# First token routing, deferred attention contexts and block placement in a fused attention and mixture-of-experts kernel

**Profiler page.** The page is one execution under the profiler, slowest core; times in us unless marked ns, Lnnn a source line. Parts: engine busy times, 40 slices in busy tenths (PEclk is TensorE's granted clock), DMA queues, the critical chain, the costliest instruction groups (busy, mean ns, idle before and its releaser), DMA issues. The chain is left out here.

```text
span 409.1 us, 8861 instructions
## 1 busy us (share of the span) xinstructions
PE 318.9 (78%) x2892; PEld 220.1 (54%) x2892; DVE 280.5 (69%) x603; ACT 206.1 (50%) x336; POOL 211.4 (52%) x164
## 2 busy tenths in 40 slices
PE   1676888778797887119877799997999999999810
PEld 0455667566575665014554466654666666666610
DVE  4463989889897968894744378995556665666610
ACT  4257677849776967203342346542444444454400
POOL 6044947747592943532306545566556456555331
PEclk9959999989998999757988899998999999999985
DMA  7957266654847287911203332333333232334210
GB/s 245 256 185 175 102 192 167 196 154 162 201 156 203 92 194 279 318 44 35 79 2 74 58 52 40 67 44 59 48 62 48 46 51 41 51 60 54 27 17 0
DMA packets 29253, 44.35 MB, mean 108 GB/s; under 512 B 6592, under 2 KB 23104, under 8 KB 28832
## 3 DMA queue, kind: packets, MB, share of 16 engines
q1 hardware_dynamic: 21728, 34.38, 28.3%
q0 software_dynamic: 7488, 9.48, 14.6%
HBM read 29.06 MB, written 9.37 MB: 94 GB/s over the span
## 5 line engine op out<-in xcount | busy, mean ns | idle before, releaser
L773 PE MATMUL ps<-ffn_w_hi,xn 128*128 x312 | 101.8, 388 | 1.3 <-ACT xn L586 1.3
L727 POOL DMA_INDIRECT out<-y_out,scatter_rows x39 | 62.7, 1608 | 74.7 <-issue 29.1
L773 PE MATMUL ps<-ffn_w_hi,region_w 128*128 x312 | 61.9, 286 | 0.8 <-DVE region_w L1518 0.8
L773 PE MATMUL ps<-ffn_w_lo,xn 128*128 x156 | 60.6, 388 | 0.0
L644 POOL TENSOR_TENSOR ffn_w_lo<-region_w,ffn_w_hi 128x1024 f16<-128x1024 f32 (+1 forms) x24 | 51.5, 2149 | 13.3 <-ACT region_w L444 13.0
L717 POOL DMA_INDIRECT region_x<-token_rows,gather_rows x39 | 40.8, 1047 | 23.6 <-DVE gather_rows L1431 12.4
L773 PEld LDWEIGHTS ps<-ffn_w_hi,xn 128*128 128x128 f16 x312 | 31.3, 100 | 36.2 <-issue 5.0
L1500 DVE SCALAR_TENSOR_TENSOR region_w<-ps,region_a 128x512 f32<-128x512 f32 x78 | 50.3, 686 | 0.0
L592 ACT ACTIVATE y_out<-region_w,slot_gate 128x256 f32<-128x256 f32 x39 | 19.8, 508 | 59.4 <-DVE region_w L1518 45.0
L580 ACT ACTIVATE region_w<-ps 128x512 f16<-128x512 f32 x39 | 23.2, 594 | 47.1 <-PE ps L1013 47.0
L773 PE MATMUL ps<-ffn_w_lo,region_w 128*128 x156 | 44.6, 286 | 0.0
(11 more groups left out here) (167 smaller groups left out, 694.0 us busy)
## 6 DMA issues: line engine op xcount, KB each, us to landing
region_w<-in_wffn SPq DMA_DIRECT2D x24, 512.0 KB, 4.3
region_a<-region_q SPq DMA_DIRECT2D x48, 128.0 KB, 3.4
region_a<-in_bffn SPq DMA_DIRECT2D x2, 1920.0 KB, 8.2
region_a<-in_y SPq DMA_DIRECT2D x8, 256.0 KB, 3.7
out<-region_x SPq DMA_DIRECT2D x8, 256.0 KB, 4.9
token_rows<-x2h SPq DMA_DIRECT2D x8, 256.0 KB, 2.2
region_x<-in_x SPq DMA_DIRECT2D x1, 1792.0 KB, 12.7
region_a<-in_bffn SPq DMA_DIRECT2D x1, 1280.0 KB, 9.0
```

The costliest lines, as they stand in the source:

```text
L727: pool.indirect_dma_start(out_flat[0:known, :], bass.IndirectOffsetOnAxis(ap=idx_s[:, i:i + 1], axis=0), yo[q][:, :], None, bounds_check=k ...
L773: mm = pe.matmul(dst, left(a, k), right(c, k), start=(n == 0), stop=(n == 3 * kts - 1))
```

**Old kernel.**

| what | value |
|---|---|
| median of 3 runs | 411.66 us (410.21 to 412.82) |
| the profiled execution | 410.97 us, span 409.1 us |
| TensorE (PE) busy | 318.9 us, 78% |
| VectorE (DVE) busy | 280.5 us, 69% |
| ScalarE (ACT) busy | 206.1 us, 50% |
| GpSimd (POOL) busy | 211.4 us, 52% |

**Reference program.**

```python
def _layernorm(x, axis=-1, eps=1e-05):
    m = jnp.mean(x, axis=axis, keepdims=True)
    v = jnp.var(x, axis=axis, keepdims=True)
    return (x - m) / jnp.sqrt(v + eps)

# attention: B, T, D = 8, 256, 256; H = 8 heads of 32; context of 256 rows; causal
q = _heads(x @ Wq.T + bq); k = _heads(y @ Wk.T + bk); v = _heads(y @ Wv.T + bv)
logits = jnp.einsum('bhqd,bhkd->bhqk', q, k) * scale + causal
ctx = jnp.einsum('bhqk,bhkd->bhqd', jax.nn.softmax(logits, axis=-1), v)
out = ctx.transpose(0, 2, 1, 3).reshape(x.shape[0], Tq, D) @ Wo.T + bo

# ffn: 2048 tokens, E = 8 experts, the best K = 2 of each token, DFF = 512
topv, topi = jax.lax.top_k(xt @ Wg.T, K)
w = jax.nn.softmax(topv, axis=-1)
comb = jnp.einsum('tke,tk->te', jax.nn.one_hot(topi, E, dtype=x.dtype), w)
g = jnp.einsum('th,efh->etf', xt, W1) + b1[:, None, :]
v = jnp.einsum('th,efh->etf', xt, W2) + b2[:, None, :]
h = jax.nn.silu(g) * v
eo = jnp.einsum('etf,ehf->eth', h, W3) + b3[:, None, :]
out = jnp.einsum('eth,te->th', eo, comb)

x = x + jnp.tanh(g_xattn[0]) * xattn(_layernorm(x), ctx_1024, ...)
x = x + jnp.tanh(g_ffn[0]) * ffn(_layernorm(x), ...)
```

**Patch.** The logits of batch 5 are taken and the first routing is started directly behind the last row maxima; the denominators and contexts of batch 6's second head group, and the output projection of batch 6, move behind the routing, which needs three PSUM banks to hold undivided contexts at once. The ranks are turned into bases (`tile_base`) ahead of the gate weights. Two weight subtractions on GpSimd move from before the gathers to behind the first two of them. Among the first blocks the router's transposes and products of batches 6 and 7 are spaced apart, the first `add_rows` goes ahead of the last `x2_low`, the second routing is placed one to three blocks earlier, and the last block is taken out of the loop with another order, its `y_mul` alternating between two PSUM banks from block 20 on. The diff, cut to its core (`y_out` reads the bank that `y_mul` wrote, and semaphore counts of the gate weights and bases are exchanged):

```diff
@@ -224,9 +224,9 @@
         rout = ps[:, 7, :]
         rout16 = rout.bitcast(F16)
         gvp = [[ps[:, 3, :], ps[:, 4, :]], [ps[:, 5, :], turn]]
-        hTp = pa
-        xTp = uden_bank.bitcast(F16)
-        yp = pb[:, 0:D]
+        hTp = uden_bank
+        xTp = pa.bitcast(F16)
...
@@ -275,7 +275,9 @@
 
         def uden(b, g):
 
-            return pa if final(b) and g == 1 else uden_bank
+            if g == 1 and isinstance(b, int) and b >= B - 2:
+                return pb if final(b) else pa
+            return uden_bank
 
         def attn_out(b):
 
@@ -537,24 +539,19 @@
                 if has(b - 2):
                     x2_turn_out(b - 2)
                 if has(b):
-                    if not final(b):
-                        split_chunk(b, 1)
+                    split_chunk(b, 1)
                     shift_out(b, 1)
-                if final(b):
-                    expo(b, 0)
                 if has(b + 1):
                     qk_high(0, b + 1)
-                if has(b - 1):
+                if has(b - 1) and not final(b):
                     ctx_high(b - 1, 1)
                 if has(b + 1):
                     qk_high(1, b + 1)
                 if has(b):
-                    if not final(b):
-                        expo(b, 0)
-                    expo(b, 1)
+                    expo(b, 0)
                     if final(b):
                         gate_exp(0)
-                        split_chunk(b, 1)
+                    expo(b, 1)
                     split_chunk(b, 2)
                 if has(b + 2):
                     x_high(b + 2)
@@ -591,33 +588,35 @@
...
             turn_out(1, 1)
+            ctx_high(B - 1, 0)
             ctx_high(B - 1, 1)
             silu(0)
-            x2_high(B - 2)
             h_high(0, 0)
             turn_out(2, 0)
             silu(1)
-
-            for i in range(2, BLOCKS):
+            x2_high(B - 2)
+
+            for i in range(2, BLOCKS - 1):
                 h_high(i - 1, (i - 1) % 2)
-                if i == 4:
-                    x2_high(B - 1)
-                if i + 1 < BLOCKS:
-                    turn_out(i + 1, (i + 1) % 2)
+                turn_out(i + 1, (i + 1) % 2)
                 silu(i)
                 if i == 3:
                     x2_turn_out(B - 2)
-                if i == 6:
+                    x2_high(B - 1)
+                if i == 5:
                     x2_turn_out(B - 1)
                 if i == LATE_TOP + 1:
                     gate_exp(1)
                 gate(i - 2, i % 2, (i - 2) % 4)
-            h_high(BLOCKS - 1, (BLOCKS - 1) % 2)
-            gate(BLOCKS - 2, (BLOCKS - 2) % 2, (BLOCKS - 2) % 4)
-            gate(BLOCKS - 1, (BLOCKS - 1) % 2, (BLOCKS - 1) % 4)
+            h_high(LAST - 1, (LAST - 1) % 2)
+            gate(LAST - 2, LAST % 2, (LAST - 2) % 4)
+            silu(LAST)
+            gate(LAST - 1, (LAST - 1) % 2, (LAST - 1) % 4)
+            h_high(LAST, LAST % 2)
+            gate(LAST, LAST % 2, LAST % 4)
 
 
         @block.gpsimd
@@ -673,15 +672,13 @@
...
-                        w_low(b, 1)
+                if has(b) and not final(b):
+                    w_low(b, 1)
                     add_bo(b)
                 if has(b + 2):
                     rstd(b + 2, var1, ve1, rs1, rstd1)
                 if has(b - 1) and not final(b):
                     rstd(b - 1, var2, ve2, rs2, rstd2)
-                if final(b):
-                    w_low(b, 1)
                 if has(b + 2):
                     x_low(b + 2)
                 if has(b - 1) and not final(b):
@@ -730,34 +727,35 @@
                                         compute_op=ALU.add).then_inc(added, 16)
 
             combine(0)
-            w_low(B - 1, 2)
             pool.wait_ge(rows_stored, 16 * EARLY_B)
             pool.wait_ge(gates_stored[0], 16)
             pool.wait_ge(base_stored, 16 * EARLY_B)
             pool.wait_ge(idx_done, 4)
-            for i in range(4):
-                gather(i, i)
+            gather(0, 0)
+            gather(1, 1)
+            w_low(B - 1, 1)
+            w_low(B - 1, 2)
+            gather(2, 2)
+            gather(3, 3)
+            add_bo(B - 1)
+            gather(4, 0)
             rstd(B - 2, var2, ve2, rs2, rstd2)
+            gather(5, 1)
             x2_low(B - 2)
-            gather(4, 0)
-            gather(5, 1)
+            gather(6, 2)
             rstd(B - 1, var2, ve2, rs2, rstd2)
+            add_rows(0, 0)
             x2_low(B - 1)
 
-            for i in range(EARLY - 6):
+            for i in range(1, BLOCKS):
                 add_rows(i, i % 2)
-                gather(i + 6, (i + 6) % 4)
-            combine(1)
-            add_rows(EARLY - 6, (EARLY - 6) % 2)
-            add_rows(EARLY - 5, (EARLY - 5) % 2)
-            pool.wait_ge(rows_stored, 16 * B)
-            pool.wait_ge(gates_stored[1], 16)
-            pool.wait_ge(base_stored, 16 * B)
-            pool.wait_ge(idx_done, 8)
-            gather(EARLY, EARLY % 4)
-            gather(EARLY + 1, (EARLY + 1) % 4)
-            for i in range(EARLY - 4, BLOCKS):
-                add_rows(i, i % 2)
+                if i == LATE_TOP + 1:
+                    combine(1)
+                if i + 6 == EARLY:
+                    pool.wait_ge(rows_stored, 16 * B)
+                    pool.wait_ge(gates_stored[1], 16)
+                    pool.wait_ge(base_stored, 16 * B)
+                    pool.wait_ge(idx_done, 8)
                 if i + 6 < BLOCKS:
                     gather(i + 6, (i + 6) % 4)
             pool.wait_ge(added, 16 * BLOCKS)
@@ -840,7 +838,12 @@
 
                 pe.wait_ge(exp_done, b * HG + g + 1)
                 if final(b) and g == 1:
+                    pe.wait_ge(mrow_done, B * HG - 1)
+                    pe.wait_ge(k_st, B)
+                elif g == 1 and isinstance(b, int) and b == B - 2:
                     pe.wait_ge(v_done, B)
+                elif final(b):
+                    pe.wait_ge(umul_done, (B - 2) * HG + 1)
                 elif begun(b * HG + g):
                     pe.wait_ge(umul_done, b * HG + g)
                 for tk, w, col in ((0, T, 0), (1, P, P)):
@@ -939,10 +942,6 @@
                     pe.wait_ge(shift_in[1], (b + 1) * 16)
                     pe.wait_ge(exp_done, b * HG + 1)
                     scores_t(b, 1, q)
-                if final(b):
-                    o_mul(b - 1)
-                if final(b - 1):
-                    r_mul(b - 2)
                 if has(b + 1):
                     v_mul(b + 1)
 
@@ -1035,42 +1037,45 @@
...
             pe.wait_ge(idx_done, 4)
             loaded = load_offsets(0)
             turn_in(0, 0, 1)
             turn_in(1, 1, 1)
+            o_mul(B - 2)
+            pe.wait_ge(wlo_done, WC * B - 1)
             gv_mul(0, 0, at[0])
+            gv_mul(1, 1, at[1])
             o_mul(B - 1)
-            gv_mul(1, 1, at[1])
             turn_h(0)
             turn_in(2, 2, 1)
-            for i in range(2, BLOCKS):
+            for i in range(2, BLOCKS - 1):
                 gv_mul(i, i % 2, at[i])
+                if i == 4:
+                    r_mul(B - 2)
+                if i == 6:
+                    r_mul(B - 1)
                 if i + 1 == loaded:
                     if loaded == EARLY:
                         pe.wait_ge(idx_done, 8)
                     if loaded < BLOCKS:
                         loaded = load_offsets(loaded)
                 turn_h(i - 1)
-                if i + 1 < BLOCKS:
-                    turn_in(i + 1, (i + 1) % 4, (i + 1) // 4 + 1)
-                if i == 2:
+                turn_in(i + 1, (i + 1) % 4, (i + 1) // 4 + 1)
+                if i == 3:
                     r_turn(B - 2)
-                if i == 3:
-                    r_mul(B - 2)
-                if i == 5:
-                    r_turn(B - 1)
-                if i == 6:
-                    r_mul(B - 1)
-                if i == LATE_TOP + 2:
+                if i == LATE_TOP + 1:
                     tile_ranks(1)
                 if i == LATE_TABLE:
                     token_table(1)
                 y_mul(i - 2, i % 2, at.pop(i - 2))
-            turn_h(BLOCKS - 1)
-            y_mul(BLOCKS - 2, (BLOCKS - 2) % 2, at[BLOCKS - 2])
-            y_mul(BLOCKS - 1, (BLOCKS - 1) % 2, at[BLOCKS - 1])
+                if i == 4:
+                    r_turn(B - 1)
+            turn_h(LAST - 1)
+            y_mul(LAST - 2, LAST % 2, at[LAST - 2])
+            gv_mul(LAST, LAST % 2, at[LAST])
+            y_mul(LAST - 1, (LAST - 1) % 2, at[LAST - 1])
+            turn_h(LAST)
+            y_mul(LAST, LAST % 2, at[LAST])
 
 
         @block.vector
@@ -1440,6 +1446,9 @@
                     x_turn_out(b + 1)
                 if has(b):
                     maxima(b, 1)
+                if final(b):
+                    logit_out(b - 2)
+                    return
                 if has(b - 1):
                     denominators(b - 1, 1)
                     context_low(b - 1, 0)
@@ -1450,8 +1459,6 @@
```

(113 more changed lines are left out.)

**After the run.** New time over old: 0.9751, so faster.

| | kernel before | changed kernel |
|---|---|---|
| median | 411.67 us (410.21 to 412.82) | 400.82 us (400.63 to 401.69) |
| ratio | 1 | 0.9751, 95% interval 0.9703 to 0.9800 |
| span of the profiled execution | 409.1 us | 398.8 us |

A forecast was written before the change was run, and what follows sets the result against it. The prediction took two chains to set the end: the first routing and, mainly, the serial output additions. 409.1 - 1 (routing) - 12 (additions) - 1 (tail) = 395 us span, plus 2 to 2.5: 397.5 us, range 391 to 404.

The forecast's parts named there:

- The main cause: Output additions: each waits for the one before to land, 4.83 us each; starting them earlier gives about 12 us.
- all blocks hang on the chain: Block stage: every block depends on the serial additions, 183.58 us over 38 steps; the mechanism was not spelled out further.
- the new seam between attention and blocks: Routing before the blocks: moved subtractions give back about 3 us, gate weights and batch 6's projection cost; net about 1 us.
- the second addition starts near 209 us: GpSimd, first addition ahead of the last x2_low: first addition near 203, second near 209 instead of 221, about 12 us earlier.
- the chain's pace hardly changes: Output additions: the spacing of 4.83 us each stays about the same, so no gain was counted for it.
- the new order of the last block: Tail of the kernel: the reordered last block gives at most 1 us, entered in the sum as 1 us.
- TensorE's 4.8 us of waits for x2T: TensorE in the first blocks: two waits, 4.8 us together, disappear, so TensorE can follow the earlier additions; no separate gain.
- TensorE at a lower clock: First blocks: TensorE, not the additions, might set the pace; the reason given for a time above the range.
- gathers come sooner: Blocks: gathers 6 and 17 come sooner, helping TensorE follow; no size given.
- 2 to 2.5 us lie between span and time: Whole kernel: measured time exceeds the profiled span by 2 to 2.5 us, added to the 395 us span.
- The slower outcome: GpSimd: second x2_low still holds until the old moment, additions keep their place, seam adds 2 to 3 us: 414 us; chance 0.03.

**Why the prediction held, and where it missed.**

The prediction was 397.5 us, between 391 and 404; 400.82 was measured, so it held, with 3.3 us too much gain.

The main cause is the one it named. Each addition to the output waits until the one before has landed, at best 4.64 us a step on average, and a row of 39 of them ends the kernel. The change starts the second addition 7.5 us sooner (220.94 to 213.42 us) and takes 2.8 us of holes out of the 37 steps behind it; together 10.3 us, which is the whole difference of the spans (409.1 to 398.8). This is a comparison of two executions: in another one, with the same instructions up to there as the old kernel, the second addition started at 218.05 us. With only the first addition and one gather moved ahead of the last `x2_low`, the operation of GpSimd that had to wait for ScalarE, the old kernel fell from 408.33 to 402.08 us (ratio 0.9856); with the addition behind it again in the new kernel and `x2_high`, the ScalarE operation it waits for, one block later, the gather still early, it lost more than half of its gain (ratio 0.9898 against 0.9751). The prediction said only that all blocks hang on the chain; the traces show how. In the old kernel the third block's scaled result waits 4.59 us for a buffer until the first addition has landed; TensorE stood 2.67 us for a gather issued behind that addition, and ran at a granted clock of 0.50 for 3 us.

Point by point:

- That the new seam between attention and blocks (routing, contexts, PSUM banks, weight subtractions) gives 1 us net: missed, though small. The routing's scan and cast did give back 3.1 us (1.66 to 0.36 and 2.04 to 0.27 us), and the first gather started 2.6 us sooner (177.72 against 180.29 us). But the two weight subtractions now stall the context subtraction of batch 6, which took 3.89 us instead of 0.48, and the output projection behind it waits 2.1 us for it and takes 2.5 us, at a granted clock of 0.50. The first products of block 0 were read out at 191.38 us against 190.77, those of block 3 at 206.20 against 204.03, later and not earlier. With the old seam and only the blocks' order changed, the kernel took 397.79 us against 408.33 of before, ratio 0.9729: a gain no smaller than that of the whole change, within intervals of half a per cent each way. The step that failed counted the stall as removed where it was moved. The Trainium skill, page "GPSIMD Engine Reference", section "Key points", says that GpSimd shares its SBUF interfaces with VectorE and contends with VectorE instructions that have two SBUF inputs or run in a two-port mode. The traces agree: the scan and the context subtraction, each with two SBUF inputs, took 1.66 and 3.89 us beside a subtraction, while a reciprocal out of PSUM that overlapped a subtraction for its last 0.7 us kept its 1.75 us. The cast, with one input, took 2.04 us beside a subtraction too; whether it ran in a two-port mode no trace here shows.
- That the second addition starts near 209 us, 12 us earlier: the mechanism was right and the size was off. It started at 213.42, 7.5 us earlier; the first stood at 206.88, not near 203. The first gate was ready 2.6 us later (205.17 against 202.56 us), and the inverse root of batch 7's variance stands ahead of the addition on GpSimd and waited for VectorE until 205.97 us. Both come with the new seam: with the old one and the new order of the blocks, the first two additions started at 203.61 and 208.85 us, where they were forecast. The step to the second was 6.5 us where 6 were allowed.
- That the chain's pace hardly changes: the mean went from 4.83 to 4.75 us, 2.8 us in all, where nothing was counted; so the total came near the forecast in part by two errors of opposite sign. The gain lies between the ninth and the 16th addition (32.6 us instead of 36.4), where the second routing had left holes. With the chain started late in the new kernel the mean was 4.64 us. TensorE's own pace is as good as that: where nothing holds it, the gates of the changed kernel are 4.56 us apart, so a faster chain would soon meet TensorE.
- That the new order of the last block gives up to 1 us, counted in full in the sum: not seen. The last four steps took 18.3 us instead of 16.7. In the four traces of kernels with the new order they took 17.8 to 18.3 us, in the four with the old order 16.7 to 17.1, so it rather costs about 1 us. No run changed it alone.
- That TensorE's 4.8 us of waits for x2T only help it to follow: too low. Taking them out alone, by placing the router's products one block later, gave a ratio of 0.9801 (404.19 us against 410.37), no less than moving the addition. A wait of 2.4 us made its block 4.5 us longer in the profiled execution of before, where the granted clock then was 0.67 for four us, and 2.9 us longer in two executions where it stayed at 1.00. It also delayed the `x2_high` on which the start of the chain hung.
- That TensorE at a lower clock might set the pace of the first blocks, the reason given for a time above the range: the clock stayed at 1.00 from 192 to 224 us, but TensorE does set the pace of the seventh to the ninth addition, which start 0.88 us behind their gates.
- That gathers come sooner by the second routing's earlier place, which had no term in the sum: by itself it brought 0.27%, within the uncertainty.
- That 2 to 2.5 us lie between span and time: it is 1.9 us in both kernels, and the forecast took 2.5.
- The slower outcome, that the last `x2_low` keeps the chain in its place, did not come; with it forced in the new kernel the time was still 1% below that of before.

**What to carry to other kernels.**

Where serial transfers end a kernel, look at what the issuing engine does before the first of them: one small operation in program order that waits for another engine (11.4 us here) shifts the whole chain, and by the buffers that the chain frees late it stops the engines that feed it. Before moving an operation of GpSimd out of the way of VectorE, look for what it will stand beside at its new place; the stall moves with it. Price a short TensorE wait by the pace of the whole block behind it, not by the wait, and compare more than one execution: the same instructions started the chain 2.9 us apart.

**What the runs showed of the hardware.**

A stall of 2.4 us on TensorE was followed by four us at a mean granted clock of 0.67, with 0.50, the 1.2 GHz level, from 208 to 210 us, so that one block took 9.1 us instead of 4.6. In two other executions with the same wait the clock stayed at 1.00 and the block took 7.4 us (with only the first addition and a gather moved, and with only the second routing moved), so what a wait costs differs between executions. The Trainium skill, page "TensorE: Matmul & The Clock Gate", section "What's actually happening", says that the engine's recent activity decides between the two levels; the trace of the kernel before agrees in that the fall came behind the wait; the other two show that the same wait need not bring it.

An indirect DMA that adds 128 rows of 256 f32 values to DRAM, started when the one before had landed, took 4.64 us a step as a mean of 37. The Trainium skill, page "DMA: Bandwidth & Descriptors", section "Rules for kernel authors", says that such an addition reads and later writes its rows with nothing holding them in between, and that the next must wait for its semaphore; no run here dropped that wait.
